# SyncE instead of ScalarE issues the transfers that collect the softmax sums

### Which function is being tuned?

```python
q = (Q @ Wq_w + Wq_b).reshape(b, tq, H, DK).transpose(0, 2, 1, 3)
k = (K @ Wk_w + Wk_b).reshape(b, tk, H, DK).transpose(0, 2, 1, 3)
v = (V @ Wv_w + Wv_b).reshape(b, tk, H, DK).transpose(0, 2, 1, 3)
scores = jnp.einsum('bhqd,bhkd->bhqk', q, k) / jnp.sqrt(jnp.float32(DK))
scores = jnp.where(mask == 0, jnp.float32(-1000000000.0), scores)
attn = jax.nn.softmax(scores, axis=-1)
out = jnp.einsum('bhqk,bhkd->bhqd', attn, v)
out = out.transpose(0, 2, 1, 3).reshape(b, tq, c)
return out @ Wo_w + Wo_b
```

### What does the change do?

`sums_across` of the first 14 tiles goes from ScalarE's order to SyncE's. In iterations 3 to 15 SyncE issues it where the join stood, behind the loads of q and k, and the join follows behind the loads of x. For tile 13 it stands among the loads of the shared expert's weights, two of them ahead of the join, which moves by one. The last two tiles were already collected by SyncE.

```diff
                 if 3 <= i < NB:
-                    join(eng, i - 3)
+                    sums_across(eng, i - 3)
                 if 1 <= i < 7:
                     load_x(i + 1)
                 if i == 1:
                     for j in due[i][0]:
                         load_half(j)
+                if 3 <= i < NB:
+                    join(eng, i - 3)
                 for j in due[i][1]:
                     load_half(j)
...
                         shared_weights(eng, moe, sw_dram, j)
-                        if j == 11:
+                        if j == 10:
+                            sums_across(eng, NB - 3)
+                        if j == 12:
                             join(eng, NB - 3)
...
                     for b, step in dividing(i, u):
-                        if step == 0 and b < NB - AWAY:
-                            sums_across(eng, b)
-                        elif step == 3 and b < NB - AWAY:
+                        if step == 3 and b < NB - AWAY:
                             shares_out(eng, b)
```

### What does the profiler show before the change?

How to read it: one execution, slowest core, us unless ns; L and a number is a source line. 1 busy time by engine, 2 the same in 40 slices (tenths; PEclk the granted TensorE clock), 3 DMA queues, 4 the chain that set the end, 5 groups by cost and what they waited for, 6 DMA issues and landing times.

```text
span 811.9 us, 21926 instructions
## 1 busy us (share of the span) xinstructions
PE 742.1 (91%) x8123; PEld 465.3 (57%) x8123; DVE 550.9 (68%) x1174; ACT 397.4 (49%) x679; POOL 335.1 (41%) x499
## 2 busy tenths in 40 slices
PE   5788999978979999998989978999999999999997
PEld 3444555545545555554454654677777777655555
DVE  6766588979888998888765678533333333358797
ACT  4125556646546666566555462344444444433331
POOL 6142235477655555455403232011121121267773
PEclk9879999999989999999999999999999999999999
DMA  5744555555544555545512213588988988844743
GB/s 176 184 139 148 170 153 171 166 166 162 156 120 139 168 150 152 154 129 160 153 40 77 87 59 111 103 165 176 168 166 175 162 166 167 146 127 125 236 145 111
DMA packets 164234, 118.26 MB, mean 146 GB/s; under 512 B 108450, under 2 KB 143522, under 8 KB 164132
## 3 DMA queue, kind: packets, MB, share of 16 engines
q1 hardware_dynamic: 146564, 82.44, 41.8%
q0 software_dynamic: 9552, 26.10, 10.6%
q10 hardware_dynamic: 8016, 8.33, 3.3%
HBM read 52.78 MB, written 38.14 MB: 112 GB/s over the span
## 4 chain that ended last, share of the span: by engine, by line
PE 55%; DVE 18%; ACT 7%; issue 6%; POOL 5%; DMA 5%; SPq 2%; ACTq 1%; DVEq 0%; POOLq 0%
PE ps_st L1887 15%; PE ps_m L1902 8%; PE ps_st L1099 5%; PE ps_st L1459 5%; DVE mx L994 5%; PE ps_o L1150 5%; PE ps_m L1173 5%; POOL p L1668 3%; PE ps_m L1249 2%; PE ps_st L1118 2%; ACT p L803 2%; PE ps_st L1134 2%; PE ps_o L1470 1%; PE ps_m L1470 1%; PE ps_m L1160 1%
## 5 line engine op out<-in xcount | busy, mean ns | idle before, releaser
L994 DVE TENSOR_REDUCE mx<-ps_st 128x4 f32<-128x1024 f32 x128 | 155.6, 1217 | 32.1 <-PE ps_st L1118 24.0
L803 ACT ACTIVATE p<-ps_st 128x1024 f32<-128x1024 f32 x128 | 131.1, 1024 | 77.7 <-PE ps_st L1134 70.2
L1887 PE MATMUL ps_st<-fwh,p 128*128 x568 | 137.9, 313 | 1.6 <-DMA p<-expert_rows 1.6
L1660 POOL DMA_DIRECT2D sorted_out<-p x71 | 38.4, 541 | 181.3 <-ACT p L1717 177.7
L1887 PE MATMUL ps_st<-fwl,p 128*128 x284 | 88.7, 312 | 0.0
L1391 POOL DMA_INDIRECT expert_rows<-hrow,slot x64 | 64.2, 1002 | 48.3 <-DVE slot L1382 27.5
L1099 PE MATMUL ps_st<-maskq,identb 64*64 64x512 bf16 x512 | 53.7, 410 | 23.9 <-DVE mx L994 23.0
L1887 PEld LDWEIGHTS ps_st<-fwh,p 128*128 128x128 f16 x568 | 55.5, 98 | 28.7 <-issue 2.5
L1099 PE MATMUL ps_st<-mb_k,identb 64*64 64x512 bf16 x256 | 52.7, 408 | 16.4 <-ACT p L803 15.7
L1459 PE MATMUL ps_st<-qk,arena 128*128 128x512 f16 x264 | 61.2, 386 | 3.0 <-DVE qk L913 1.8
L1459 PE MATMUL ps_st<-q,arena 128*128 128x512 f16 x264 | 59.6, 379 | 3.1 <-DVE qk L913 2.2
(11 more groups left out here) (237 smaller groups left out, 1752.2 us busy)
## 6 DMA issues: line engine op xcount, KB each, us to landing
arena<-ffn_dram SPq DMA_DIRECT2D x20, 544.0 KB, 5.0
sorted_out<-p POOLq DMA_DIRECT2D x71, 128.0 KB, 3.2
qk_scratch<-arena SPq DMA_DIRECT2D x32, 256.0 KB, 2.6
qk<-qk_scratch SPq DMA_DIRECT2D x44, 128.0 KB, 3.0
arena<-ctx_dram SPq DMA_DIRECT2D x16, 256.0 KB, 3.6
hT_dram<-hT ACTq DMA_DIRECT2D x16, 256.0 KB, 2.5
out_dram<-xr SPq DMA_DIRECT2D x16, 256.0 KB, 3.1
xr<-x_dram SPq DMA_DIRECT2D x7, 512.0 KB, 4.2
```

What stands on the lines that cost most here:

```text
L803: eng.activation(expo[n % 4][:, :, :], ps_st[pair["T", n]][:, :].rearrange("p (h q) -> p h q", h=4), ACT.Exp, scale=SCALE).then_inc(s_e, 1)
L994: eng.tensor_reduce(mx[b % 2][:, qt, :].rearrange("p (h g j) -> p h g j", h=2, g=HG)[:, :, hg, :], ps_st[pair["S", 8 * b + n]][:, :].rearr ...
L1660: eng.dma_start(sorted_out[k * P:(k + 1) * P, :], ys[k % 3][:, :]).then_inc(r_st[k % 3], 16)
L1887: last = mm(o[:, 0:INTER], xgT[k % NXG][:, xl, dc, :], (fwh, fwl)[wl][:, bass.ds(e, 1), w0 + dc * INTER:w0 + (dc + 1) * INTER], start=dc = ...
```

### How long did it take before?

| | us |
|---|---|
| median of 3 runs | 814.96 |
| the profiled execution | 814.07 |
| its span | 811.9 |
| TensorE busy | 742.1 (91%) |
| VectorE busy | 550.9 (68%) |
| ScalarE busy | 397.4 (49%) |
| GpSimd busy | 335.1 (41%) |

### What happened to the run time?

Slower: a run takes 0.67% more time than it did.

| kernel | median, us | lowest to highest | executions |
|---|---|---|---|
| before | 813.98 | 811.3 to 819.09 | 24 |
| after | 819.68 | 813.96 to 826.07 | 24 |

The ratio after to before is 1.0067 (95% interval 1.0047 to 1.0087), which is 5.5 us more; the two medians lie 5.7 us apart.

The account below looks back on a forecast made before the run. The prediction took a ring of short waits to bound the kernel where the change acts. VectorE's stalls adding 11 us, less 3 us for ScalarE, gave 823 us, 8 times in 10 between 812 and 835.

Parts of the forecast that it names:

- What bounds the kernel: One score buffer makes TensorE wait for VectorE's 128 reductions of 1217 ns; a delay of VectorE there tends to reach TensorE.
- The size of the waits: VectorE stalls at the reciprocal for late sums: 0.7 to 3.6 us a tile, mean 2.0, 26 us over 13 tiles.
- the seven sums: Landing times of the sums worked out for seven tiles, giving VectorE stalls of 0.7 to 3.6 us, 2.0 us mean.
- the landing: Time from the collection's last issue until the sums have landed, taken as 3.0 us from the start of the join.
- How much of them reaches the end: VectorE, busy some 20.5 of 23.3 us a tile, absorbs part of its stalls; somewhat under half, 11 us, reaches the end.
- ScalarE's relief: Two issues a tile, about 1.1 us, leave ScalarE; 0.1 to 0.3 us a tile counts, 1 to 4 us over 13.
- The sum: 11 us of VectorE's stalls reach the end, 3 us is taken back for ScalarE: 823 us predicted.
- The direction: Whole kernel slower by over 0.5%, chance 0.63; within 0.5%, 0.22; faster by over 0.5%, 0.15.
- the range: Time of the whole changed kernel between 812 and 835 us, 8 times in 10.
- The join and the loads of x: On SyncE, the later join, at about 257.5 to 260, stays ahead of its reader; moved loads of x cost nothing.

### Why the prediction came out as it did

The main cause of the measured loss is a wait of VectorE. SyncE issues the collection of the sums behind its eight loads of q and k, the sums land after VectorE has reached their reciprocal, and VectorE stops in front of a reduction that TensorE needs. Waits there rose from 2.2 to 16.1 us. With the reciprocal alone moved behind that reduction, and the sums as late as ever, the changed kernel took 808.61 us and not 819.68 (0.9924 and 1.0067 of the time before), while the same move in the kernel before gave nothing (1.0014).

- **What bounds the kernel.** I said that a delay of VectorE in front of a reduction reaches TensorE. It does: TensorE's idle time put down to the reductions rose from 23.0 to 33.6 us, and 14.2 us of waits taken away gave 11.6 us back.
- **The size of the waits.** I forecast 26 us over 13 tiles, 2.0 us a tile (with the 1.1 us for two issues that I wrote down, the seven sums come to 1.9 us in the mean); the profile has 13.9 us more than before. The term that missed is the landing. I took 3.0 us after the last issue, from a collection that ScalarE issued while SyncE's loads were being issued. Behind those loads the sums landed 1.2 to 1.6 us after it in nearly every tile (in one, 323.99 to 325.56). In the seven tiles that the 2.0 us came from, the waits were 5.9 us, 0.8 us a tile.
- **How much of them reaches the end.** I forecast somewhat under half, 11 of 26 us, on the ground that VectorE has 2 to 3 us of idle time a tile. It was 11.6 of 14.2 us, about four fifths. The idle time stands elsewhere in the tile: in front of this reduction TensorE's scores were ready, and little absorbs a stop there (in one tile VectorE's 1.68 us became 1.22 us of TensorE's). This miss and the one above cancelled: that 11 us was met is luck, by two wrong factors. Nor is four fifths a constant: in the kernel before with ScalarE's issues one unit later, taking 12.0 us of waits away by the same move of the reciprocal gave 3.9 us back (0.9988 to 0.9940); why less of them counts there was not found.
- **ScalarE's relief.** I forecast 1 to 4 us, taking the idle time in front of one activation as the measure: issues ended at 251.17, and the activation started at 251.28. It is some 6 to 8 us. With two spare issues and their transfers put back into the changed kernel without its waits, 0.9924 went to 1.0017, 7.6 us; with the issues kept on ScalarE but one unit later, and no waits on either side, 1.0014 went to 0.9940, 6.0 us. In most tiles the activation behind the issues does come only 0.21 us earlier after ScalarE's copy (2.38 us before, 2.17 after), as forecast; in two it comes 0.9 us earlier, and over 13 tiles it is 4.8 us. So one tile was not the mean. Where the rest acts was not followed. The chain of waits of the kernel before pointed the right way: it ran through those two issues for 0.63 us in one tile and for 7.6 us in all, and I had set it aside for a gap of 0.1 us. That this is 7.6 us as well is partly chance: the chain of the changed kernel ran through the landing of the sums for 5.9% of the same stretch, 19.5 us, and the waits taken away gave 11.6 us.
- **The sum.** Forecast: 11 - 3 = 8 us, 823 us from 815. Measured: 11.6 us of waits, less 7.6 us of ScalarE's issues, is 4.0 us, against 5.5 us for the whole change. The other 1.5 us is what the changed kernel, with its waits gone and ScalarE's issues put back, still takes more than the kernel before (1.0017); its interval (0.9997 to 1.0038) includes no difference at all. The direction, the cause and the range held, and the sum was too large because the relief was mis-sized.
- **The join and the loads of x.** I said that they cost nothing. The kernel before with the join alone moved took 814.37 us, 0.9985 (0.9957 to 1.0014).

The Trainium skill says in "DMA: Bandwidth & Descriptors", section "Issuing engines are not separate DMA queues", that starting transfers from several engines saves only the sequencer's time to start them, and that this is usually small beside the transfer. What the change saved on ScalarE was such time, 1.1 us a tile. It was not small here: the landing beside it took 1.2 to 1.6 us, and the relief came to some 6 to 8 us of the kernel's time.

### What carries over to other kernels?

When a transfer moves to another engine's queue, look at two places: what stands ahead of it in the new queue, and what the reader of its data holds up when it stops. Here the second was cheap to mend: the reader moved by one instruction, and a change that lost 0.7% gained 0.8%. To judge what an issue on a busy engine costs, sum the chain of waits over the whole stage rather than read the gap in front of the next instruction in one tile; here the chain was near for the issues (7.6 us) and too large for the landing (19.5 us against 11.6), so it ranks candidates and an experiment sizes them. And an experiment that adds a cost may take one away by the same edit: with ScalarE's issues one unit later, the waits and the relief cancelled to 0.9988, and only a second experiment told that from "harmless".

### What did the runs show of the hardware that I had not expected?

- The same two transfers of 8 KB landed 1.2 to 1.6 us after their last issue when SyncE issued them behind its loads, and by the start of the join behind them 2.5 to 4.3 us after it when ScalarE issued them, mostly while SyncE was issuing the loads (251.17 to 254.18, 298.00 to 302.33 in the kernel before; in some tiles SyncE reached the join only then, so the time is an upper bound). A later issue is therefore not late by its full delay. The issuing engine alone does not make the difference: in the kernel before with ScalarE's issues one unit later, in one tile ScalarE's last issue ended at 180.51, 1 us behind SyncE's last load (179.48), and the join started at 181.84, 1.3 us later. The loads in flight are the likely cause; no experiment varied them alone.
- The executions of one kernel spread with the granted clock: those of the kernel before took 811.17 us at 0.987 and 819.99 us at 0.975, two executions taken on the same chip. A difference of 5.5 us can thus vanish between two single profiles (811.9 and 812.4 us), while the waits in them show it.
